# Attention with two score passes: operands in groups of head pairs, value product per key tile in four column groups, causal masks by GpSimd, a longer lead

## What was changed

Loads of q_t and k_t for the first attention come in groups of one, one, two, two and two head pairs, the second query half in two parts; at most four items are under way, since four semaphores are reused and a store waits for the load four items back. In GpSimd's order the DMA of a unit's maxima now comes ahead of that unit's loads. The lead is 9 steps for both attentions, in place of 6. The value product follows every step, 2 steps behind (3 in the causal one), as four products of 256 queries in the four column groups of TensorE: two heads by two quarters of the queries. Its result is therefore half as wide, the fold matrix is gone, and `out_tiles` is two transposes. The masks of the transposed scores are no longer added by TensorE: GpSimd zeroes the upper triangle of the exponentials in `pt`. The weights of the last FFN's first two experts are loaded in six pieces from unit 3 on and split in units 9 to 14, in place of two loads in units 0 and 1 and splits in units 3, 5, 7, 9, 11 and 13.

```diff
-              (1, 4, 8, 0, 2), (0, 4, 8, 0, 1), (0, 0, 8, 1, 2)]
-    s_st0 = [sem(f"qk0_stored{n}") for n in range(len(items0))]
-    s_in0 = [sem(f"qk0_in{n}") for n in range(len(items0))]
+    groups0 = [(0, 1), (1, 2), (2, 4), (4, 6), (6, 8)]
+    items0 = [(op, p0, p1, 0, 2 - (op == 0)) for p0, p1 in groups0 for op in (1, 0)] + [(0, 0, 4, 1, 2), (0, 4, 8, 1, 2)]
+    s_st0 = [sem(f"qk0_stored{n}") for n in range(4)]
+    s_in0 = [sem(f"qk0_in{n}") for n in range(4)]
...
-        pool.wait_ge(s_st0[n], 64)
+        pool.wait_ge(s_st0[n % 4], 64 * (n // 4 + 1))
         for par in range(2):
-            load_rows(pool, (q0_t, k0_t)[op], par, p0, p1, slice(HALF * h0, HALF * h1), (scr_q, scr_k)[op][par], s_in0[n])
-
-    LOAD0_AT = {-1: (0, 1, 2, 3), 0: (4, 5), 1: (6, 7), 3: (8,)}
+            load_rows(pool, (q0_t, k0_t)[op], par, p0, p1, slice(HALF * h0, HALF * h1), (scr_q, scr_k)[op][par], s_in0[n % 4])
+
+    LOAD0_AT = {-1: (0, 1, 2, 3), 0: (4, 5), 2: (6, 7), 4: (8, 9), 5: (10,), 6: (11,)}
...
         def sync(sp):
             for n, (op, p0, p1, h0, h1) in enumerate(items0):
+                if n >= 4:
+                    sp.wait_ge(s_in0[n % 4], 32 * (n // 4))
                 done = 1 + max(i for i, (o, m, hf) in enumerate(units0) if o == op and h0 <= hf < h1)
                 sp.wait_ge(s_qk0h, done)
                 sp.wait_ge(s_qk0l, done)
                 for m in range(2):
                     store_rows(sp, (scr_q, scr_k)[op][m], parts0[2 * op + m], slice(HD * p0, HD * p1),
-                               slice(HALF * h0, HALF * h1), op, s_st0[n])
+                               slice(HALF * h0, HALF * h1), op, s_st0[n % 4])
...
-    def attention(tag, causal, q_t, k_t, operands, loads, v_ready, extra_pool):
+    def attention(tag, causal, q_t, k_t, operands, loads, v_ready, extra_pool, lead, rows_off, pv_lag):
...
-            due[i] = later = min(tstart[tiles[i][0]] - LEAD, later - 1)
+            due[i] = later = min(tstart[tiles[i][0]] - lead, later - 1)
         ring = [(due[i], 1, "scores", i) for i in range(len(tiles))]
-        rows_at = [due[send[u] - 1] + 2 for u in range(NU)]
+        rows_at = [due[send[u] - 1] + rows_off for u in range(NU)]
         ring += [(rows_at[u], 2, "rows", u) for u in range(NU)]
-        out_at = [tstart[u + 1] + 3 for u in range(NU)]
+        out_at = [tstart[u + 1] + pv_lag + 1 for u in range(NU)]
         ring += [(out_at[u], 0, "out", u) for u in range(NU)]
         ring.sort()
...
+        def diagonal(s):
+
+            u, kt, _ = steps[s]
+            return causal and P * kt >= HALF * units[u][1]
+
+        masked = [sum(map(diagonal, range(s + 1))) for s in range(NS)]
...
             def gpsimd(pool):
-                loads(pool, -1)
-                for v in range(NU):
+                def split_max(v):
                     b = v % 2
-                    p, qh = units[v]
                     pool.wait_ge(s_neg, v + 1)
                     if v >= 2:
                         pool.wait_ge(s_nmT, v - 1)
@@ -698,11 +699,30 @@
                     pool.wait_ge(s_nm, 2 * v + 1)
                     pool.tensor_tensor(nmp[:, b, :, 1, :], nm, nmp[:, b, :, 0, :].bitcast(F32), ALU.subtract)\
                         .then_inc(s_nm, 1)
-                    loads(pool, v)
+
+                def place_max(v):
+                    p, qh = units[v]
                     pool.wait_ge(s_nmE, v + 1)
-                    pool.dma_start(q_t[SLOTS:SLOTS + 97:32, p, HALF * qh:HALF * qh + HALF], nmt[:, b, :])\
-                        .then_inc(s_nmR[b], 16)
-                    extra_pool(pool, v)
+                    pool.dma_start(q_t[SLOTS:SLOTS + 97:32, p, HALF * qh:HALF * qh + HALF], nmt[:, v % 2, :])\
+                        .then_inc(s_nmR[v % 2], 16)
+
+                def mask(s):
+                    q0 = steps[s][2]
+                    pool.wait_ge(s_e, 2 * s + 2)
+                    pool.affine_select(pt[:, s % 4, :, q0:q0 + P], pt[:, s % 4, :, q0:q0 + P], [[0, 2], [1, P]], ALU.is_ge,
+                                       0.0, base=0, channel_multiplier=-1).then_inc(s_msk, 1)
+
+                loads(pool, -1)
+                for s in range(-len(tiles), NS + 6):
+                    if 1 <= s < NS + 1 and diagonal(s - 1):
+                        mask(s - 1)
+                    for v in range(NU):
+                        if s == rows_at[v]:
+                            split_max(v)
+                        if s == rows_at[v] + 1:
+                            place_max(v)
+                            loads(pool, v)
+                            extra_pool(pool, v)
...
                 def out_tiles(n, u):
-                    p, qh = units[u]
                     slot_free(n)
                     pe.wait_ge(s_oE, u + 1)
-                    for i in range(4):
-                        rows = slice(0, 64 if causal and qh == 0 and i == 0 else P)
-                        m = pe.matmul(PS[:, 2 * (n % 2), 64 * i:64 * i + 64], o_t[rows, u % 2, P * i:P * i + P],
-                                      fold[rows, :], start=True, stop=True)
+                    for i in range(2):
+                        m = pe.transpose(PS[:, 2 * (n % 2), P * i:P * i + P], o_t[:, u % 2, P * i:P * i + P], ident[:])
                     m.then_inc(s_oT, 1)
...
-                                      q_t[rows, p, HALF * qh + q0:HALF * qh + HALF], start=True,
-                                      stop=not (causal and P * kt >= HALF * qh))
-                    if causal and P * kt >= HALF * qh:
-                        for par in range(2):
-                            m = pe.matmul(PS[:, 4 + (2 * s + par) % 3, q0:q0 + P], ident_b[:], mask_b[:, 1, :],
-                                          start=False, stop=True)
+                                      q_t[rows, p, HALF * qh + q0:HALF * qh + HALF], start=True, stop=True)
                     m.then_inc(s_T, 1)
 
-                def pv(g):
-                    u, kt, _ = steps[2 * g]
+                def pv(s):
+                    u, kt, q0 = steps[s]
                     p, qh = units[u]
-                    pe.wait_ge(s_e, 4 * g + 4)
+                    pe.wait_ge(s_e, 2 * s + 2)
+                    if diagonal(s):
+                        pe.wait_ge(s_msk, masked[s])
                     if kt == 0 and u >= 1:
                         pe.wait_ge(s_oE, u)
-                    for odd in range(2):
-                        q0 = steps[2 * g + odd][2]
-                        for par in range(2):
-                            j = 2 * odd + par
-                            w = VW * ((2 * par + p // 4) if shared else (8 * par + p))
-                            m = pe.matmul(PS[32 * j:32 * j + 32, 7, q0:HALF], vaug[:, kt + odd, w:w + 32],
-                                          pt[:, (2 * g + odd) % 4, par, q0:HALF], start=kt == 0,
-                                          stop=s_last(u, kt), skip_group_check=True)
+                    for par in range(2):
+                        w = VW * ((2 * par + p // 4) if shared else (8 * par + p))
+                        for half in range(2):
+                            j = 2 * par + half
+                            lo, hi = max(q0, 256 * half), 256 * half + 256
+                            if lo < hi:
+                                m = pe.matmul(PS[32 * j:32 * j + 32, 7, lo - 256 * half:256], vaug[:, kt, w:w + 32],
+                                              pt[:, s % 4, par, lo:hi], start=kt == 0, stop=s + 1 == tstart[u + 1],
+                                              skip_group_check=True)
                     m.then_inc(s_pv, 1)
...
-                    if 2 <= s < NS + 2 and s % 2 == 0:
-                        pv((s - 2) // 2)
+                    if pv_lag <= s < NS + pv_lag:
+                        pv(s - pv_lag)
...
-                        if s % 2 == 0 and s >= 4:
-                            act.wait_ge(s_pv, (s - 4) // 2 + 1)
+                        if s >= 4:
+                            act.wait_ge(s_pv, s - 3)
...
-                        if s == tstart[v + 1] + 1:
-                            act.wait_ge(s_pv, groups_before(v + 1))
+                        if s == tstart[v + 1] + pv_lag - 1:
+                            act.wait_ge(s_pv, tstart[v + 1])
                             if v >= 2:
                                 act.wait_ge(s_oT, v - 1)
-                            act.activation(o_t[:, v % 2, :], PS[:, 7, :], ACT.Copy).then_inc(s_oE, 1)
+                            act.activation(o_t[:, v % 2, :], PS[:, 7, 0:256], ACT.Copy).then_inc(s_oE, 1)
 
             @staticmethod
...
-    att0 = attention("att0", False, q0_t, k0_t, operands0, loads0, lambda pe: pe.wait_ge(s_vaug0, NT), split_f0)
+    att0 = attention("att0", False, q0_t, k0_t, operands0, loads0, lambda pe: pe.wait_ge(s_vaug0, NT), split_f0, 9, 3, 2)
...
-        if piece == 0:
-            eng.wait_ge(s_w1_ld[e % 2], 16 * (e // 2 + 1))
+        if e < 2:
```

(65 more changed lines are left out.)

## The program it belongs to

```python
# first attention: 16 heads, no mask
scores = jnp.einsum('bhqd,bhkd->bhqk', q, k) * SCALE
attn = jax.nn.softmax(scores, axis=-1)
out = jnp.einsum('bhqk,bhkd->bhqd', attn, v)
...
# second attention: 16 query heads on 4 key heads, rotary, causal
scores = jnp.einsum('bhqk,bhsk->bhqs', Q, K) / jnp.sqrt(jnp.float32(k))
scores = jnp.where(causal[None, None], scores, -jnp.inf)
A = jax.nn.softmax(scores, axis=-1)
Y = jnp.einsum('bhqs,bhsk->bhqk', A, V)
...
x = x + _layernorm(_L0_attn_ref(_layernorm(x), ...))
x = x + _layernorm(_L0_ffn_ref(_layernorm(x), ...))
x = x + _layernorm(_L1_attn_ref(_layernorm(x), ...))
x = x + _layernorm(_L1_ffn_ref(_layernorm(x), ...))
```

## Where the time went without the edit

| what | value |
|---|---|
| time, median of 3 | 1039.87 us |
| profiled execution, its own time | 1032.74 us |
| its span | 1030.9 us |
| busy: TensorE, VectorE, ScalarE, GpSimd | 865.0, 586.4, 475.1, 336.2 us |
| records of `scores_t` (two a step) in 150 to 200 us | 60, which is 30 steps |
| records of `scores_t` in 70 to 90, 90 to 110, 110 to 130 us | 12, 22, 16 |
| records of `scores_t` in 560 to 580, 640 to 660 us (causal) | 22, 24 |
| mean granted TensorE clock in 60 to 100, 100 to 140, 140 to 180 us | 0.64, 0.87, 1.00 |
| DMA of the maxima to q_t, from issue to landing, min, median, max | 1.7, 1.8, 14.3 us |

### Its profile

The page is one execution under the profiler, slowest core; times in us unless marked ns, Lnnn a source line. Parts: engine busy times, 40 slices in busy tenths (PEclk is TensorE's granted clock), DMA queues, the critical chain, the costliest instruction groups (busy, mean ns, idle before and its releaser), DMA issues.

```text
span 1030.9 us, 12672 instructions
## 1 busy us (share of the span) xinstructions
PE 865.0 (84%) x4600; PEld 557.9 (54%) x4600; DVE 586.4 (57%) x892; ACT 475.1 (46%) x904; POOL 336.2 (33%) x378
## 2 busy tenths in 40 slices
PE   6755688888876999994849999988699999999995
PEld 4511233333335777773724444434578888888884
DVE  6653577777717577767444566641664444445444
ACT  3123566676665554663104455563442433333333
POOL 3120000233003454633522322200223655556542
PEclk9857899999998999997858999995699999999998
DMA  7786500010000200000392000000011001110001
GB/s 217 173 221 97 83 2 6 37 62 2 1 2 0 85 1 1 1 1 0 105 275 102 2 2 2 2 2 1 0 62 62 29 33 62 62 62 0 1 1 41
DMA packets 21458, 48.97 MB, mean 48 GB/s; under 512 B 5044, under 2 KB 9332, under 8 KB 19860
## 3 DMA queue, kind: packets, MB, share of 16 engines
q0 software_dynamic: 10368, 31.27, 11.7%
q1 hardware_dynamic: 10884, 16.83, 5.9%
q10 hardware_dynamic: 144, 0.07, 0.0%
HBM read 36.61 MB, written 13.63 MB: 49 GB/s over the span
## 4 chain that ended last, share of the span: by engine, by line
PE 66%; DVE 11%; ACT 8%; DMA 7%; issue 4%; POOL 2%; SPq 1%; ACTq 0%; DVEq 0%; POOLq 0%
PE PS L522 34%; PE PS L782 10%; PE PS L762 8%; DMA q_t<-nmt 5%; ACT pt L826 4%; DVE mx L860 4%; PE PS L749 3%; PE PS L728 3%; PE PS L767 1%; DMA scr_q<-parts 1%; DVE stats L322 1%; DVE f_g L1273 1%; PE PS L733 1%; POOL rstd L336 1%; DVE h_lo L1284 1%
## 5 line engine op out<-in xcount | busy, mean ns | idle before, releaser
L860 DVE TENSOR_REDUCE mx<-PS 128x2 f32<-128x1024 f32 (+1 forms) x224 | 244.0, 1109 | 117.1 <-PE PS L728 81.9
L826 ACT ACTIVATE pt<-PS 128x512 f32<-128x512 f32 x448 | 223.2, 552 | 178.9 <-PE PS L762 108.3
L762 PE MATMUL PS<-q_t,k_t 64*128 64x512 f32 x448 | 109.8, 485 | 59.9 <-DMA q_t<-nmt 29.8
L1753 DVE TENSOR_TENSOR m_glo<-m_g,m_ghi 128x512 fp32r<-128x512 f32 x64 | 82.6, 1290 | 127.6 <-ACT m_ghi L1733 127.6
L762 PEld LDWEIGHTS PS<-q_t,k_t 64*128 64x128 f32 x448 | 44.6, 193 | 186.1 <-ACT pt L826 113.6
L1769 POOL TENSOR_TENSOR m_sw<-m_s,wb 128x512 f32<-128x512 f32 x64 | 82.7, 1293 | 138.5 <-ACT m_s L1599 112.2
L782 PE MATMUL PS<-pt,vaug 128*32 128x512 f32 (+3 forms) x896 | 120.4, 595 | 7.8 <-ACT o_t L835 5.3
L728 PE MATMUL PS<-k_t,q_t 64*128 64x512 f32 (+1 forms) x448 | 104.2, 461 | 18.3 <-DMA q_t<-scr_q 11.2
L1599 ACT ACTIVATE m_s<-PS 128x512 f32<-128x512 f32 x64 | 38.3, 598 | 166.2 <-PE PS L522 166.2
L522 PE MATMUL PS<-xhi,w_hi 128*128 128x512 f32 x256 | 100.8, 394 | 0.0
L522 PE MATMUL PS<-xhi,w_lo 128*128 128x512 f32 x256 | 100.6, 393 | 0.0
(11 more groups left out here) (238 smaller groups left out, 1548.0 us busy)
## 6 DMA issues: line engine op xcount, KB each, us to landing
stage<-in_w_f POOLq DMA_DIRECT2D x9, 1536.0 KB, 6.9
q_t<-scr_q POOLq DMA_DIRECT2D x4, 1024.0 KB, 10.2
k_t<-scr_k POOLq DMA_DIRECT2D x8, 256.0 KB, 5.1
scr_q<-parts SPq DMA_DIRECT2D x4, 512.0 KB, 9.0
k_t<-scr_k POOLq DMA_DIRECT2D x2, 1024.0 KB, 10.2
scr_k<-parts SPq DMA_DIRECT2D x6, 256.0 KB, 4.8
scr_q<-parts SPq DMA_DIRECT2D x6, 256.0 KB, 9.5
q_t<-scr_q POOLq DMA_DIRECT2D x2, 768.0 KB, 11.8
```

Of the source, the lines that this page charges most:

```text
L762: m = pe.matmul(PS[:, 4 + (2 * s + par) % 3, q0:HALF], k_t[rows, keys_of(p), P * kt:P * kt + P], q_t[rows, p, HALF * qh + q0:HALF * qh + H ...
L826: act.activation(pt[:, s % 4, par, q0:HALF], PS[:, 4 + (2 * s + par) % 3, q0:HALF], ACT.Exp, scale=0.25).then_inc(s_e, 1)
L860: dve.tensor_reduce(mx[:, u % 4, qt:qt + 5:4, kh], PS[:, 2 * (n % 2):2 * (n % 2) + 2, 0:w], AX.X, ALU.max).then_inc(s_max, 1)
L1753: dve.tensor_tensor(m_glo[:, k % 3, :], m_g[:, k % 2, :], m_ghi[:, k % 3, :].bitcast(F32), ALU.subtract)\
```

## On the chip

Run time went down by 8.9%.

The kernel with the change takes 944.18 us (median of 4 runs, 940.48 to 948.39) against 1038.42 us (median of 4 runs of the kernel before, 1033.26 to 1067.47, those of the first table and one beside the new kernel). The ratio is 0.9109, with a 95% interval of 0.9038 to 0.918: 8 to 10% faster. The profiled executions are 1032.74 and 947.39 us, 85 us apart.

The account below looks back on a forecast made before the run. The prediction took TensorE to bound the first attention, less by its work than by its order. Its terms, 16 + 20 + 12 + 8 + 6 - 14 = 48 us saved, gave 990 us, range 962 to 1018.

Parts of the forecast that it names:

- the masks: Causal attention: 102 mask matmuls between transposed scores and exponentials, 14.6 us busy, go to GpSimd beside this; 12 us gained.
- the longer prologue: Both attentions: a cost of about 3 us an attention, counted within the 14 us subtracted.
- the worth of the value product: First attention: value product in halves fits under the exponentials; 1.52 us a step, 0.15 less over about 105 steps, 16 us.
- the fold and the narrower copy: Unit ends: two transposes take half the fold's 1.1 us; perhaps 8 us show over 32 units, narrower eviction included.
- steadier steps in the causal attention: A further gain of 6 us from steadier steps.
- The extra overhead: Value product has twice the instructions: about 0.05 us a step lost, within the 14 us subtracted.
- The start: First attention's start: DMA of the maxima behind operand loads loses 29 us; issuing first, pacing and longer lead remove about 20.
- The remark that part comes back as waits for operands: First attention's start: the rest of the 29 us returns as operand waits of units 1 and 2, wanted earlier.
- The rival: 256-column products cost nearly as much as 512: 112 us more on TensorE, about 1059 us; slower by over 2%: chance 0.05.

Follow-up runs that it names:

- lumps put back alone: The kernel after with two steps' value products (16 records, same 256-query products) issued together every second step: 967.96 us, ratio 0.942 to the kernel before.

## Review

### Why the prediction was wrong

The main cause of the gain (944 us, 94 us less by the medians, 85.3 us of the profiled span) is the value product: computed for one key tile at every step, with a result half as wide, it took waits for the exponentials and the fold out of TensorE's stream. Put alone into the kernel before, it shortened the first attention by 31.5 us of the 47.4 that the whole change saved there. In the causal attention the largest part is the masks: with those of the transposed scores back on TensorE it took 178.3 us in place of 159.0, 19.3 more. Two more parts were put back. With both the old loads and the old lead the first attention took 230.6 us in place of 213.1, 17.5 more. With the expert weights of the last FFN at their old places, beside the masks on TensorE, the causal attention took 187.7 us in place of 178.3, 9.4 more.

The prediction said 990 us, 962 to 1018. The direction was right; the sum of 48 us (which from 1039.87 gives 992, written as 990) was little more than half of the 85 that the span lost. These runs split the 83.1 us that the two attentions lost (260.5, 230.6, 213.1 us in the first; 194.7, 187.7, 178.3, 159.0 in the causal one):

| part | forecast, us | by the runs, us |
|---|---|---|
| value product and fold in both attentions, with the longer prologue of the causal one | 16 + 8 + 6 - 8 - 3 = 19 | 29.9 + 7.0 = 36.9 |
| loads, their order and the lead in the first attention | 20 - 3 = 17 | 17.5 |
| masks of the transposed scores | 12 | 19.3 |
| places of the expert weights | 0 | 9.4 |
| sum | 48 | 83.1 |

- **The step that failed: the worth of the value product, "1.52 us a step, 0.15 less over about 105 steady steps: 16 us", with 8 us for the fold and the narrower copy, 6 us for steadier steps in the causal attention, and 8 us taken off for the doubled instructions.** Measured was 36.9 us in place of 19, half of what the sum lacked. In the first attention a step takes 1.37 us against 1.67, 0.30 less in place of 0.15, so about 31 us over 105 steps, with the extra instructions and the missing fold in it; in the run with the value product alone it took 1.43. The forecast left much of the old waiting in place. The trace shows TensorE following itself, 0.45 us of transposed scores, 0.23 of scores and 0.57 of value product, 1.25 us, as long as the exponentials of 1.20 us are covered. This step time could have been added up from the pieces of the chain of the kernel before (0.45 + 0.23 + half of 0.99 is 1.18), with the overhead on top; the forecast took the old step and subtracted a guess.
- The part that is the order's: lumps put back alone cost 17.5 us in the first attention and 2.5 in the causal one.
- The fold and the narrower copy: 8 us were forecast over both attentions. Of the 47.4 us of the first attention, 17.5 (order) and 17.5 (lead and loads) leave 12.4 us, by difference and not by a run of its own. The rows fit: 1.11 to 0.44 us a unit for the turn is 10.7 us over 16 units, and the copy fell from 606 to 392 ns, 3.4 us more. The chain of the kernel before has 1.03 us of fold and 0.50 us of copy at the end of a unit, that of the kernel after 0.41 us of turn and as a rule no copy. So this term was too small too: 12.4 us in the first attention alone.
- The extra overhead was real as work and wrongly priced as time. The value product's busy time rose from 120.4 to 144.0 us over the kernel, 24 us, more than the 8 subtracted, yet the step shrank, since that work fills time in which TensorE used to wait for ScalarE.
- The start: 20 of 29 us were forecast to go by issuing the maxima first, pacing the loads and the longer lead. 17.5 us is what the three give together; some of it comes through the clock, which was at its lower level for 54 us of that stage without them and for 41 us with them. But they replace each other: with the old loads alone the first attention took 1.9 us more, with the old lead alone 3.4 us less. The remark that part comes back as waits for operands held: TensorE waited 14.0 us for them in the kernel after, where the chain has three pieces of 7.6 to 7.8 us, two of them below. The Trainium skill, "DMA: Bandwidth & Descriptors", Issuing engines are not separate DMA queues, says that DMAs of all engines run on the same 16 DMA engines and interleave. The traces agree in effect: the small DMA of the maxima lands in 1.8 us as a rule and took up to 14.3 us among the loads.

```profile
57.98 7.62 DMA q_t<-scr_q
...
85.04 7.71 DMA q_t<-scr_q
```

- The expert weights: the prediction put their new places at nothing, and they went with 9.4 us. That kernel had 22 us more at 1.2 GHz between 520 and 560 us, an estimate of 7 to 10 us, and its clock was as low in all four of its executions. By what way the old places lower the clock stays open.
- A wait that the prediction left out: in the kernel before the causal attention also began with a DMA of the maxima behind loads, on the chain of 500 to 560 us.

```profile
529.01 12.23 DMA q_t<-nmt
```

  The kernel after has none there. But from the stage's first score to its first transposed score it takes 18.2 us, where it was 21.0, so the gain is 2.8 us; and with the old order of the DMAs alone it was 21.5 us again in a stage of 158.7 us, no longer than the 159.0 of the kernel after.
- The masks: 12 us were counted, 19.3 measured. The group of 128 mask products is busy for 19.2 us in its stage. Each sat between the transposed scores and everything after them, so its time was on the path; the row the forecast used had only 102 of the 128, and it discounted them. By an estimate from the time at the lower clock, 1 to 4 us of the difference are the clock's. The order of the loads against the maxima was also the old one in that run, but alone it left this stage at 158.7 us.
- The longer prologue: 3 us an attention were subtracted. The old lead alone gave 3.4 us back in the first attention and 0.3 in the causal one, and 942.33 us in all. That term was about right in the first attention, and the longer lead is not worth having beside paced loads.
- The rival, 256 columns costing nearly as much as 512 and the kernel at 1059 us, fell: 0.57 us against 0.99 for eight records.

In the causal attention the account is less firm, since the clock moves with the parts. The value product alone, in the kernel before, made this stage 12.0 us longer, with 112 us of it at the lower clock in place of 47. With the estimate of 21 to 29 us for that, it would have saved 9 to 17 us. The 7.0 us of the table too are a net value, and the lumps put back alone cost 2.5 us. The stages of the kernels before and after have the same mean clock, 0.88. How much of the 35.7 us is order and how much is clock can't be settled from single profiles.

### What to carry to other kernels

When an engine alternates between several streams, write down its own pieces for one period and see which of the others' pieces they must cover; here the new step, 1.25 us on the chain, was the sum of TensorE's own pieces, and not the old step less a part. Work that sits between a product and its consumer on the bottleneck engine can cost all of its busy time and is worth moving to a less busy engine (0.4 us instructions on GpSimd took some 19 us off), if the consumer has a few steps of slack. Add up what an edit takes off the end of a unit as well as off a step. Two remedies for one wait should be tried singly: here either one did nearly all the work. TensorE still bounds the first attention, and VectorE's maximum stands close behind it, with 1.22 of the 1.37 us of a step.

### What was not expected of the hardware

TensorE's granted clock stayed at 1.2 GHz for almost 90 us of steps, 508 to 597 us, in the causal attention of the kernel before with the new value product alone, with TensorE shown busy in 20.00 of 20 us in window after window. In the kernel before the same stage was back at 2.4 GHz about 8 us after its steps began at 541 us. Ahead of the long stretch TensorE had been busy for 13.2 of 20 us, with the clock already at its lower level. Such stretches can be worth tens of microseconds: for like steps of two kernels with the same stream, the rate at the lower level was 0.67 of that at the upper. The mean clock also goes with the spread of a kernel's own times: the value product alone gave 1010.02 and 995.19 us in two executions with mean clocks of 0.89 and 0.907.
